# A fused pairwise-interaction tower: bias folding moved to VectorE, folding events spread, K loads released block by block

## The chip, the cores and the metric

One core of a Trainium2 chip. The metric is the device time of one launch in microseconds (us). Inputs lie in HBM in the layouts that the host gives them; the layout work is outside the time.

## The reference

For 1024 samples, 32 embedding tables are looked up (64 floats each). Every pair of fields (496 pairs) gives one number through a 64x64 matrix of its own; these numbers go through a linear layer to 256, are joined by 16 dense values, and pass a small tower.

```python
e = jnp.stack([tbl_0[ids[:, 0]], ..., tbl_31[ids[:, 31]]], axis=1)   # 1024 x 32 x 64
p = e[:, rows, :]; q = e[:, cols, :]                                  # rows, cols: all pairs i < j
pij = jnp.einsum('bpe,dpe,bpd->bp', p, kernel, q)
z = pij @ W.T + b                                                     # 1024 x 256
h = jnp.concatenate([z, dense_ctx], axis=1)
h = jnp.maximum(h @ W_top1 + b_top1, 0.0)
h = jnp.maximum(h @ W_top2 + b_top2, 0.0)
y = h @ W_top3
```

## The kernel before

All is float32. The batch is worked in five passes of 128, 256, 256, 256 and 128 rows. A pass takes 16 blocks; a block is two fields (128 columns) of the pass's rows. GpSimd gathers each block by indirect DMAs, two per tile of 128 rows, into one of 8 slots (`gathered`); it waits until the block 8 before has been transposed. TensorE transposes a block into the PSUM buffer `tp` and ScalarE copies it to `xt`. K, the pair matrices (8 MB), stays in SBUF as `kres`, 124 steps of 64 KB.

A macro is 4 steps (pass of 128 rows) or 2 steps (256 rows): TensorE multiplies K by the transposed fields into one of three PSUM buffers `t_ps` (line 368), VectorE multiplies the result elementwise by the other fields into `prod` (line 472), and, some macros later, TensorE sums over the embedding dimension with a selector matrix into `acc` (line 386). TensorE may start macro i only when VectorE is done with macro i - 3. There are 248 macros. Seven small copies of ScalarE (`mix`, recorded at line 487 as `mixed`) prepare operands for some steps; those for macro 2 are placed ahead of macro 0's end on ScalarE, behind the copies of the events before macro 0.

`W` and `W_top1` are multiplied with each other once (`w_eff`), so that the numbers of a pair go directly into the first layer of the tower, and the two biases likewise (`b_eff`). This folding is cut into events: ("w", 0) to ("w", 3) for the four quarters of the weights (line 342, two matmuls of 512 columns, recorded as four) and ("b", 0) for the biases (line 348). An event ("x", blocks) is the transposition of one or two blocks (line 337). All events share `tp`: an event's matmuls wait until ScalarE has stored the event before it. Their order is the list `EVENTS` (lines 134 to 137). `event_places()` walks through the macros with a rough clock of its own and places each event: before the macro that needs it, or ahead of (PRE) or behind (POST) a group of sums. Before macro 0 stand w0 x0 w1 x1 w2 x2 w3 x3; before macro 1 stand b and x4; x5, x6 and x7 stand before macros 2, 3 and 5; (8,9) is PRE and (10,11) POST at macro 6, (12,13) POST at macro 10. In the second pass, (20,21) is before macro 33, (22,23) before macro 38, (24,25) before macro 45.

SP issues the loads in this order: indices, identity, K chunks 0 and 1, the other indices, the selector, K chunks 2 to 11, the tower's weights. K chunks 2 to 5 each wait for a gathered block (`K_HELD`: 2, 4, 5 and 6); the others are issued one after the other behind them. ScalarE issues the loads of `W`, `W_top1` and the two biases. The tower (lines 404 to 443) runs at the end.

Of the kernel before, what the change touches and what calls it, by code (L numbers as in the profile page):

```python
# [8 lines left out]
ALU = mybir.AluOpType  # L9
ACT = mybir.ActivationFunctionType  # L10

FIELDS, DIM, BATCH, DENSE = 32, 64, 1024, 16
P = 128
BLOCKS = FIELDS // 2
C_OUT, H1, H2 = 256, 512, 256
# [43 lines left out]
NSTEPS = len(STEPS)  # L59
# [10 lines left out]
QUARTERS = 4  # L70
# [42 lines left out]
NB = NPASS * BLOCKS  # L113
GSLOTS = 8
# [16 lines left out]


SINGLES = 8
EVENTS = [e for n in range(QUARTERS) for e in (("w", n), ("x", (n,)))] + [("b", 0)]
EVENTS += [("x", (b,)) for b in range(QUARTERS, SINGLES)] + [("x", (b, b + 1)) for b in range(SINGLES, NB, 2)]
EVENT_OF = {b: e for e, (kind, bs) in enumerate(EVENTS) if kind == "x" for b in bs}
FOLDED = max(e for e, (kind, _) in enumerate(EVENTS) if kind != "x") + 1

# [58 lines left out]

K_CHUNKS = [(0, 4), (4, 8), (8, 16)] + [(s, min(s + 12, NSTEPS)) for s in range(16, NSTEPS, 12)]  # L200
K_CHUNK_OF = {s: c for c, (a, b) in enumerate(K_CHUNKS) for s in range(a, b)}
K_HELD = {2: 2, 3: 4, 4: 5, 5: 6}
TOWER_LOADS = 3


def build(nc, dense_t, ids, tables, w_pair, b_pair, w1, b1, w2, b2, w3, kres_in, ident_in, sel_in, out):
    ctx = ExitStack()
    with ctx:  # L208
        def sb(name, shape, dt=F32):
            return ctx.enter_context(nc.sbuf_tensor(name, shape, dt))  # L210

        def sem(name):
            return ctx.enter_context(nc.semaphore(name))

        xt = sb("xt", [P, BLOCKS, XT_ROWS])
        kres = sb("kres", [P, NSTEPS * P])
# [7 lines left out]
        b2_sb = sb("b2_sb", [P, H2 // P])  # L224
        b_eff = sb("b_eff", [P, H1 // P])
        b1_sb = sb("b1_sb", [P, H1 // P])
        bp_sb = sb("bp_sb", [P, C_OUT // P])
        ident = sb("ident", [P, P])
        sel = sb("sel", [P, 62])
        idx = sb("idx", [P, BATCH // P, FIELDS], I32)  # L230
# [3 lines left out]
        w1_sb = pij[:, 2:4, HALF:]  # L234
# [6 lines left out]
        acc = ctx.enter_context(nc.psum_tensor("acc", [P, 512], F32))  # L241
# [5 lines left out]
        ident_loaded = sem("ident_loaded")  # L247
        sel_in_sb = sem("sel_in_sb")
        idx_rest_in = sem("idx_rest_in")
        w_in = sem("w_in")  # L250
        bias_in = sem("bias_in")
        k_in = [sem(f"k_in{c}") for c in range(len(K_CHUNKS))]
        block_in = [sem(f"block_in{i}") for i in range(GSLOTS)]
        tp_filled = sem("tp_filled")
# [15 lines left out]
        @block.sync  # L270
        def _(sp):
            def load_k(c):
                a, b = K_CHUNKS[c]
                sp.dma_start(kres[:, a * P:b * P], kres_in[:, a * P:b * P]).then_inc(k_in[c], 16)

            def free_rows(x, g):
                return x[32 * g + FREE_ROW:32 * g + 32, QUARTERS - 1, :]

            ids_at = ids.rearrange("(t p) f -> p t f", p=P)
            sp.dma_start(idx[:, 0, :], ids_at[:, 0, :]).then_inc(idx_in, 16)  # L280
            sp.dma_start(ident[:], ident_in).then_inc(ident_loaded, 16)
            load_k(0)
            load_k(1)
            sp.dma_start(idx[:, 1:, :], ids_at[:, 1:, :]).then_inc(idx_rest_in, 16)
            sp.dma_start(sel[:], sel_in).then_inc(sel_in_sb, 16)
            for c in range(2, len(K_CHUNKS)):
                if c in K_HELD:
                    sp.wait_ge(block_in[K_HELD[c]], landed(K_HELD[c]))
                load_k(c)
            for dst, src in ((w2_sb[:], w2.rearrange("(c p) n -> p c n", p=P)), (w3_sb[:], w3), (b2_sb[:], b2)):  # L290
                sp.dma_start(dst, src).then_inc(tower_in, 16)
            sp.wait_ge(tp_stored, FOLDED)
            for g in range(4):
                row = C_OUT + FREE_ROWS * g
                sp.dma_start(free_rows(w_eff, g), w1[row:row + FREE_ROWS, :]).then_inc(w_eff_in, 16)
            for p in range(NPASS):
                sp.wait_ge(pij_ready, QUARTERS * (p + 1))
                rows = slice(PASS_AT[p], PASS_AT[p] + PASS_ROWS[p])
                for g in range(4):
                    sp.dma_start(free_rows(pij, g)[:, rows],  # L300
                                 dense_t[FREE_ROWS * g:FREE_ROWS * (g + 1), rows]).then_inc(dense_in[p], 16)
            sp.wait_ge(act_done, HALVES * (4 + 2 + 1))
            sp.dma_start(out, y_sb).then_inc(out_done, 16)
            sp.wait_ge(out_done, 16)
# [20 lines left out]
        def _(pe):  # L325
            def event(e):
                kind, what = EVENTS[e]
                if e:
                    pe.wait_ge(tp_stored, e)
                if kind == "x":  # L330
                    if what[0] == 0:
                        pe.wait_ge(ident_loaded, 16)
                    for n, b in enumerate(what):
                        pe.wait_ge(block_in[b % GSLOTS], landed(b))
                        for t in range(tiles_in(b)):
                            at = (n * tiles_in(b) + t) * P
                            mm = pe.transpose(tp[:, at:at + P], gathered[b % GSLOTS][:, t, :], ident[:])  # L337
                elif kind == "w":
                    if what == 0:
                        pe.wait_ge(w_in, 32)  # L340
                    for c in range(2):
                        mm = pe.matmul(tp[:], wp_sb[:, c, P * what:P * (what + 1)], w1_sb[:, c, :],  # L342
                                       start=(c == 0), stop=(c == 1))
                else:
                    pe.wait_ge(bias_in, 32)
                    for m in range(H1 // P):
                        for c in range(2):
                            mm = pe.matmul(tp[:, m:m + 1], w1_sb[:, c, P * m:P * (m + 1)], bp_sb[:, c:c + 1],  # L348
                                           start=(c == 0), stop=(c == 1))
                mm.then_inc(tp_filled, 1)  # L350

            seen = {"k": -1, "x": -1}
# [21 lines left out]
            def sum_over_e(g):  # L374
# [13 lines left out]
                                           start=(c == 0), stop=(c == 15 or first + s >= NSTEPS - 2))  # L388
                mm.then_inc(summed, 1)

            for i in range(NM):
                for e in EVENTS_BEFORE.get(i, ()):
                    event(e)
                products(i)
                for e in EVENTS_PRE.get(i, ()):
                    event(e)
                if i in SUMS_BEHIND:
                    if SUMS_BEHIND[i] == 0:
                        pe.wait_ge(sel_in_sb, 16)
                    sum_over_e(SUMS_BEHIND[i])  # L400
                for e in EVENTS_POST.get(i, ()):
                    event(e)
# [43 lines left out]
        def _(dve):  # L446
# [11 lines left out]
            def multiply(i):  # L458
# [14 lines left out]
                                                   ALU.mult)  # L473
                last.then_inc(prod_ready, 1)

            for i in range(NM):
                multiply(i)

        @block.scalar
        def _(act):  # L480
            act.dma_start(wp_sb, w_pair.rearrange("(c p) n -> p c n", p=P)).then_inc(w_in, 16)  # L481
            act.dma_start(w1_sb, w1[0:C_OUT, :].rearrange("(c p) n -> p c n", p=P)).then_inc(w_in, 16)
            act.dma_start(bp_sb[:], b_pair).then_inc(bias_in, 16)
            act.dma_start(b1_sb[:], b1).then_inc(bias_in, 16)

            def copy(dst, src):
                return nc.scalar.activation(dst, src, ACT.Copy)  # L487
# [1 line left out]
            def store(e):  # L489
                kind, what = EVENTS[e]  # L490
                act.wait_ge(tp_filled, e + 1)
                if kind == "x":
                    p, n, k = what[0] // BLOCKS, what[0] % BLOCKS, len(what)
                    if XT_AFTER[p] is not None:
                        act.wait_ge(prod_ready, last_macro(XT_AFTER[p]) + 1)
                    last = copy(xt[:, n:n + k, XT_AT[p]:XT_AT[p] + PASS_ROWS[p]],
                                tp[:, 0:k * PASS_ROWS[p]].rearrange("p (k n) -> p k n", k=k))
                elif kind == "w":
                    last = copy(w_eff[:, what, :], tp[:])
                else:  # L500
                    act.wait_ge(bias_in, 32)
                    for m in range(H1 // P):
                        last = nc.scalar.activation(b_eff[:, m:m + 1], tp[:, m:m + 1], ACT.Identity,  # L503
                                                    bias=b1_sb[:, m:m + 1])
                last.then_inc(tp_stored, 1)

            def mix(n):
# [38 lines left out]
                act.wait_ge(mm_done, n + 1)  # L546
                nc.scalar.activation(dst, banks[n % len(banks)], ACT.Relu, bias=bias).then_inc(act_done, 1)  # L547

            act.wait_ge(tp_stored, FOLDED)
            act.wait_ge(tower_in, 16 * TOWER_LOADS)  # L550
            for half in range(HALVES):
                for m in range(4):
# [12 lines left out]
def lay_out(inputs):  # L565
# [19 lines left out]
    def columns(x):  # L585
        return np.ascontiguousarray(x.reshape(-1, P).T)
# [1 line left out]
    return {  # L588
        "dense_t": np.ascontiguousarray(a["dense_ctx"].T), "ids": a["ids"],
        **{f"tbl_{f}": a[f"tbl_{f}"] for f in range(FIELDS)},  # L590
        "w_pair": w_pair, "b_pair": columns(a["L0_rec_b"]),
        "w1": a["W_top1"], "b1": columns(a["b_top1"]), "w2": a["W_top2"], "b2": columns(a["b_top2"]),
        "w3": columns(a["W_top3"]), "kres": kres.reshape(P, NSTEPS * P),
        "ident": np.eye(P, dtype=np.float32), "sel": sel,
    }
# [15 lines left out]
```

## Time and profile before

| | before |
|---|---|
| time, median of 3 runs | 447.61 us (447.46 to 449.6) |
| own time of the profiled execution | 449.07 us |
| its span, first to last instruction | 447.3 us |
| mean granted TensorE clock | 0.981 |

The profiled execution lies 1.46 us over the median; 1.77 us of its own time lie outside the span. PE is TensorE's matmuls, PEld its weight loads, DVE is VectorE, ACT ScalarE, POOL GpSimd, SP the engine that issues most loads. PEclk is the clock that TensorE was granted, in tenths of full speed (2.4 GHz). A number such as L368 is a line of the kernel; since a helper does ScalarE's copies, they all carry L487. "Idle before, releaser" is the time for which an engine stood still ahead of an instruction and what it had waited for.

### The profile page before, as it was taken

Reading aid. Unit: us, or ns where it says so; the run is one execution under the profiler, and the core shown is the slowest. Engines: PE = TensorE matmul, PEld = TensorE weight load, DVE = VectorE, ACT = ScalarE, POOL = GpSimd, SP = SyncE. Lnnn points to the kernel's source line nnn. Section 1 sums busy time; section 2 is a strip of 40 time slices with the busy share of each in tenths; the row PEclk is TensorE's granted clock in tenths of the full one; section 3 lists DMA queues with packets and bytes.
Section 4 is the critical chain, followed back from the end, with each engine's and each line's share of the span. In section 5 each row is a group of like instructions: output and inputs, shape, how many; then the busy total and the mean of one; then the engine's idle time right before and its main releaser. Section 6 shows DMA issues by size and latency. Waiting matters only on the chain.

```text
span 447.3 us, 11699 instructions
## 1 busy us (share of the span) xinstructions
PE 429.2 (96%) x5224; PEld 308.7 (69%) x5224; DVE 288.5 (64%) x268; ACT 95.8 (21%) x227; POOL 242.2 (54%) x260
## 2 busy tenths in 40 slices
PE   3689999999999999999999999999999999999997
PEld 1268999766777767777777667776667789975442
DVE  0034887777888787877777877777788888860000
ACT  1322215030030042300301333013105022202122
POOL 5777777777777777777777777777700000000000
PEclk9956999999999999999999999999999999999999
DMA  5498111111111111111111111111100000000000
GB/s 176 144 354 314 30 27 30 29 27 28 28 28 28 28 28 29 29 28 29 28 27 29 28 28 30 26 29 28 27 4 1 1 4 3 3 3 2 0 0 0
DMA packets 13155, 19.18 MB, mean 43 GB/s; under 512 B 6225, under 2 KB 6945, under 8 KB 13106
## 3 DMA queue, kind: packets, MB, share of 16 engines
q0 software_dynamic: 8192, 8.40, 9.4%
q1 hardware_dynamic: 4082, 8.99, 5.7%
q10 hardware_dynamic: 832, 1.05, 0.7%
q8 instruction: 41, 0.67, 0.6%
q14 instruction: 8, 0.07, 0.1%
HBM read 18.42 MB, written 0.00 MB: 41 GB/s over the span
## 4 chain that ended last, share of the span: by engine, by line
PE 96%; ACT 2%; DMA 1%; issue 0%; ACTq 0%
PE t_ps L368 53%; PE acc L386 26%; PE t_ps L412 9%; PE tp L337 5%; PE tp L342 2%; DMA pij<-w_dram 1%; ACT xt L487 1%; PE tp L348 1%; ACT w_eff L487 1%; PE t_ps L441 0%; ACT b_eff L503 0%; ACTq L208 0%; ACT kres L487 0%; ACTq L481 0%
## 5 line engine op out<-in xcount | busy, mean ns | idle before, releaser
L472 DVE TENSOR_TENSOR prod<-t_ps,xt 128x1024 f32<-128x1024 f32 (+1 forms) x248 | 270.8, 1148 | 103.1 <-PE t_ps L368 99.2
L318 POOL DMA_INDIRECT gathered<-tbl_dram,idx x256 | 242.0, 945 | 81.2 <-issue 76.5
L368 PE MATMUL t_ps<-xt,kres 64*128 64x256 f32 (+1 forms) x2480 | 240.2, 346 | 4.2 <-ACT xt L487 4.2
L368 PEld LDWEIGHTS t_ps<-xt,kres 64*128 64x128 f32 x2480 | 201.4, 192 | 40.0 <-issue 16.9
L386 PE MATMUL acc<-prod,sel 128*32 128x256 f32 (+1 forms) x2480 | 120.7, 339 | 0.0
L386 PEld LDWEIGHTS acc<-prod,sel 128*32 128x32 f32 x2480 | 69.6, 110 | 39.8 <-DVE prod L472 8.3
L487 ACT ACTIVATE xt<-tp 128x512 f32<-128x512 f32 (+2 forms) x44 | 21.2, 481 | 175.9 <-PE tp L337 175.8
L487 ACT ACTIVATE mixed<-xt 64x256 f32<-64x256 f32 (+2 forms) x140 | 55.3, 395 | 1.7
L487 ACT ACTIVATE pij<-acc 128x256 f32<-128x256 f32 (+1 forms) x20 | 6.8, 342 | 115.0 <-PE acc L386 115.0
L412 PE MATMUL t_ps<-pij,w_eff 128*128 128x512 f32 x64 | 28.0, 595 | 0.0
L337 PEld LDWEIGHTS tp<-ident,gathered 128*128 128x128 f32 x128 | 13.8, 142 | 20.4 <-issue 12.5
L337 PE MATMUL tp<-ident,gathered 128*128 128x128 f32 x128 | 24.2, 296 | 3.6 <-ACT w_eff L487 2.8
L472 DVE TENSOR_TENSOR prod<-t_ps,mixed 128x1024 f32<-128x1024 f32 (+1 forms) x20 | 20.1, 1004 | 9.0 <-issue 7.2
L412 PEld LDWEIGHTS t_ps<-pij,w_eff 128*128 128x128 f32 x64 | 12.0, 190 | 14.7 <-issue 14.5
L342 PE MATMUL tp<-pij 128*128 128x512 f32 x16 | 9.7, 739 | 7.5 <-DMA pij<-w_dram 6.4
L412 PE MATMUL t_ps<-kres,w_sb 128*128 128x512 f32 x32 | 13.9, 592 | 0.0
L547 ACT ACTIVATE kres<-t_ps,b_eff 128x512 f32<-128x512 f32 x8 | 5.5, 687 | 28.5 <-PE t_ps L412 28.5
L412 PEld LDWEIGHTS t_ps<-kres,w_sb 128*128 128x128 f32 x32 | 6.1, 190 | 7.7 <-issue 7.7
L342 PEld LDWEIGHTS tp<-pij 128*128 128x128 f32 x16 | 3.2, 223 | 10.6 <-DMA pij<-w_dram 6.4
L547 ACT ACTIVATE kres<-t_ps,b_sb 128x512 f32<-128x512 f32 x4 | 2.7, 687 | 11.0 <-PE t_ps L412 11.0
L487 ACT ACTIVATE w_eff<-tp 128x512 f32<-128x512 f32 x4 | 2.4, 597 | 12.1 <-PE tp L342 12.1
L348 PE MATMUL tp<-bp_sb,pij 128*128 128x1 f32 x16 | 2.5, 286 | 0.0
(10 smaller groups left out, 8.1 us busy)
## 6 DMA issues: line engine op xcount, KB each, us to landing
kres<-kres_dram SPq DMA_DIRECT2D x9, 768.0 KB, 8.7
gathered<-tbl_dram,idx POOLq DMA_INDIRECT x256, 2.4
pij<-w_pair_dram ACTq DMA_DIRECT2D x1, 512.0 KB, 4.1
pij<-w_dram ACTq DMA_DIRECT2D x1, 512.0 KB, 5.2
kres<-kres_dram SPq DMA_DIRECT2D x2, 256.0 KB, 5.7
kres<-kres_dram SPq DMA_DIRECT2D x1, 512.0 KB, 3.6
w_sb<-w_dram SPq DMA_DIRECT2D x1, 512.0 KB
pij<-dense_t_dram SPq DMA_DIRECT2D x12, 4.0 KB
```

The costliest lines, as they stand in the source:

```text
L318: pool.indirect_dma_start(out=gathered[b % GSLOTS][:, t, DIM * half:DIM * (half + 1)], out_offset=None, in_=tables[f], in_offset=bass.Indi ...
L337: mm = pe.transpose(tp[:, at:at + P], gathered[b % GSLOTS][:, t, :], ident[:])
L342: mm = pe.matmul(tp[:], wp_sb[:, c, P * what:P * (what + 1)], w1_sb[:, c, :], start=(c == 0), stop=(c == 1))
L348: mm = pe.matmul(tp[:, m:m + 1], w1_sb[:, c, P * m:P * (m + 1)], bp_sb[:, c:c + 1], start=(c == 0), stop=(c == 1))
L368: mm = pe.matmul(t_ps[:, i % TBUFS, h, s * rows:(s + 1) * rows], kres[64 * h:64 * h + 64, (first + s) * P:(first + s + 1) * P], xt[64 * h: ...
L386: mm = pe.matmul(acc[32 * col:32 * col + 32, 0:rows], sel[:, 30 - 2 * c:62 - 2 * c], prod[:, i % PRODS, h, s * rows:(s + 1) * rows], start ...
L412: mm = pe.matmul(banks[n % len(banks)], w, x, start=(k == 0), stop=(k == len(terms) - 1))
L472: last = nc.vector.tensor_tensor(to[:, :, s:s + at, :], t[:, :, s:s + at, :], factors(i, s, at), ALU.mult)
L487: return nc.scalar.activation(dst, src, ACT.Copy)
L547: nc.scalar.activation(dst, banks[n % len(banks)], ACT.Relu, bias=bias).then_inc(act_done, 1)
```

## The change

1. The list of events: w3 moves behind x4, w2 behind x2, and ("b", 0) is gone. The new order is w0 x0 w1 x1 x2 w2 x3 x4 w3 x5 ... Before macro 0 stand w0 x0 w1 x1 x2 w2 x3, before macro 1 x4, before macro 2 w3 and x5. `event_places()` then places (10,11) PRE of macro 10 (it was POST of 6), (14,15) POST of 14 (PRE), and (18,19) PRE of 29 (POST of 26); one group of mixing copies moves from macro 29 to 30. All others keep their places.
2. The biases: VectorE multiplies a transposed copy of `W_top1` (0.5 MB, laid out by the host) by the pair bias, broadcast to all partitions, reduces it along 256 columns and adds the first layer's bias, just before macro 40's multiplication. The loads for it go out from SP behind K, those of ScalarE for the biases are gone. ScalarE waits for the result before the tower.
3. K: the chunks are 4, 4 and then 12 steps each (4, 4, 8, then 12 before), and chunk c, for c from 2 to 9, waits until block c - 2 has landed.
4. TensorE waits for the identity matrix once, before everything; `WARM_UPS` is 0, so its loop issues nothing.

```diff
-EVENTS = [e for n in range(QUARTERS) for e in (("w", n), ("x", (n,)))] + [("b", 0)]
-EVENTS += [("x", (b,)) for b in range(QUARTERS, SINGLES)] + [("x", (b, b + 1)) for b in range(SINGLES, NB, 2)]
+EVENTS = [("w", 0), ("x", (0,)), ("w", 1), ("x", (1,)), ("x", (2,)), ("w", 2), ("x", (3,)), ("x", (4,)), ("w", 3)]
+EVENTS += [("x", (b,)) for b in range(5, SINGLES)] + [("x", (b, b + 1)) for b in range(SINGLES, NB, 2)]
...
-K_CHUNKS = [(0, 4), (4, 8), (8, 16)] + [(s, min(s + 12, NSTEPS)) for s in range(16, NSTEPS, 12)]
+K_CHUNKS = [(0, 4), (4, 8)] + [(s, min(s + 12, NSTEPS)) for s in range(8, NSTEPS, 12)]
...
-K_HELD = {2: 2, 3: 4, 4: 5, 5: 6}
+K_HELD = {c: c - 2 for c in range(2, 2 + GSLOTS)}
+WARM_UPS = 0
+FOLD_BIAS_AT = 40
...
+            for dst, src in ((w1t_sb[:], w1t.rearrange("p (m c) -> p m c", c=C_OUT)), (bp_sb[:], b_pair), (b1_sb[:], b1)):
+                sp.dma_start(dst, src).then_inc(bias_in, 16)
...
-                else:
-                    pe.wait_ge(bias_in, 32)
-                    for m in range(H1 // P):
-                        for c in range(2):
-                            mm = pe.matmul(tp[:, m:m + 1], w1_sb[:, c, P * m:P * (m + 1)], bp_sb[:, c:c + 1],
-                                           start=(c == 0), stop=(c == 1))
...
+            pe.wait_ge(ident_loaded, 16)
+            for _ in range(WARM_UPS):
+                pe.matmul(acc[:, 0:P], ident[:], ident[:], start=True, stop=True)
...
+            def fold_bias():
+                dve.wait_ge(bias_in, 48)
+                nc.vector.tensor_tensor(w1t_sb[:], w1t_sb[:], bp_sb[:].unsqueeze(1).to_broadcast([P, H1 // P, C_OUT]),
+                                        ALU.mult).then_inc(bias_steps, 1)
+                dve.wait_ge(bias_steps, 1)
+                nc.vector.tensor_reduce(b_fold[:], w1t_sb[:], mybir.AxisListType.X, ALU.add).then_inc(bias_steps, 1)
+                dve.wait_ge(bias_steps, 2)
+                nc.vector.tensor_tensor(b_eff[:], b_fold[:], b1_sb[:], ALU.add).then_inc(bias_steps, 1)
+
             for i in range(NM):
+                if i == FOLD_BIAS_AT:
+                    fold_bias()
                 multiply(i)
...
-            act.dma_start(bp_sb[:], b_pair).then_inc(bias_in, 16)
-            act.dma_start(b1_sb[:], b1).then_inc(bias_in, 16)
...
-                else:
-                    act.wait_ge(bias_in, 32)
-                    for m in range(H1 // P):
-                        last = nc.scalar.activation(b_eff[:, m:m + 1], tp[:, m:m + 1], ACT.Identity,
-                                                    bias=b1_sb[:, m:m + 1])
...
-            act.wait_ge(tp_stored, FOLDED)
+            act.wait_ge(bias_steps, 3)
```

## Rows read from the trace of the kernel before

**Rows 1.** The page: busy us of each engine, clock by slices.

```profile
PE 429.2 (96%) x5224; PEld 308.7 (69%) x5224; DVE 288.5 (64%) x268; ACT 95.8 (21%) x227; POOL 242.2 (54%) x260
...
PEclk9956999999999999999999999999999999999999
```

**Rows 2.** Table by stretch: busy us (instructions), clock, DMA share, GB/s.

```profile
11.50:22.90 11.40, 8.06 (x32) 3.48 (x32) 0.00 (x0) 3.86 (x11) 8.59 (x10) 1.00 0.48 141
...
24.50:41.00 16.50, 14.04 (x105) 12.10 (x104) 6.25 (x7) 4.09 (x15) 12.54 (x14) 0.50 1.02 397
...
41.50:60.00 18.50, 18.50 (x407) 17.02 (x410) 13.38 (x16) 3.96 (x12) 14.16 (x15) 1.00 0.22 49
```

**Rows 3.** Chain that ended last, 0 to 62 us: start, us, what.

```profile
6.42 3.80 PE tp L342 x4
...
18.31 2.00 PE tp L342 x4
...
20.98 0.34 PE tp L337
...
21.77 1.16 PE t_ps L368 x16
22.93 2.44 PE tp L348 x16
...
26.16 0.49 PE tp L337
...
27.10 2.08 PE t_ps L368 x16
...
37.44 3.78 PE t_ps L368 x32
41.22 0.37 PE tp L337 x2
...
43.85 3.77 PE t_ps L368 x64
```

**Rows 4.** Timeline of ScalarE, 21 to 24 us.

```profile
21.66 2.33 ACT L487 ACTIVATE mixed<-xt 64x128 f32<-64x128 f32 x7
```

**Rows 5.** SP's K issues, and gathers' us to landing: from 26.5 and 50 us.

```profile
12.59 13.75 SPq L274 DMA_DIRECT2D kres<-kres_dram  x10
...
gathered<-tbl_dram,idx POOLq DMA_INDIRECT x2, 5.7
...
gathered<-tbl_dram,idx POOLq DMA_INDIRECT x1, 2.5
```

**Rows 6.** Timeline of GpSimd: last gathers of blocks 9, 21, 23, 25.

```profile
27.80 0.94 POOL L318 DMA_INDIRECT gathered<-tbl_dram,idx  x1 [0.30 <-issue]
...
72.78 0.94 POOL L318 DMA_INDIRECT gathered<-tbl_dram,idx  x1 [0.30 <-issue]
...
82.78 0.94 POOL L318 DMA_INDIRECT gathered<-tbl_dram,idx  x1 [0.30 <-issue]
...
92.76 0.94 POOL L318 DMA_INDIRECT gathered<-tbl_dram,idx  x1 [0.30 <-issue]
```

**Rows 7.** Timeline of TensorE: transposes of (20,21), (22,23), (24,25), and products between.

```profile
81.14 0.66 PE L337 MATMUL tp<-ident,gathered 128*128 128x128 f32 x4
...
90.95 0.66 PE L337 MATMUL tp<-ident,gathered 128*128 128x128 f32 x4
...
97.81 2.86 PE L368 MATMUL t_ps<-xt,kres 64*128 64x256 f32 x24
100.60 0.66 PE L337 MATMUL tp<-ident,gathered 128*128 128x128 f32 x4
```

**Rows 8.** VectorE: two groups by shape, whole span; timeline row of macros 38 to 41.

```profile
L472 DVE TENSOR_TENSOR prod<-t_ps,xt 128x1024 f32<-128x1024 f32 x216 | 251.0, 1217 | 71.1 <-PE t_ps L368 71.1
L472 DVE TENSOR_TENSOR prod<-t_ps,xt 128x512 f32<-128x512 f32 x32 | 20.9, 683 | 32.0 <-PE t_ps L368 28.1 <-issue 3.9
...
93.47 4.62 DVE L472 TENSOR_TENSOR prod<-t_ps,xt 128x1024 f32<-128x1024 f32 x4 [2.25 <-PE t_ps L368]
```

More of the change, by code:

```diff
@@ L196, with build @@
     MIX_AT.setdefault(at, []).append(n)
-K_CHUNKS = [(0, 4), (4, 8), (8, 16)] + [(s, min(s + 12, NSTEPS)) for s in range(16, NSTEPS, 12)]
+K_CHUNKS = [(0, 4), (4, 8)] + [(s, min(s + 12, NSTEPS)) for s in range(8, NSTEPS, 12)]
 K_CHUNK_OF = {s: c for c, (a, b) in enumerate(K_CHUNKS) for s in range(a, b)}
-K_HELD = {2: 2, 3: 4, 4: 5, 5: 6}
+K_HELD = {c: c - 2 for c in range(2, 2 + GSLOTS)}
+WARM_UPS = 0
+FOLD_BIAS_AT = 40
 TOWER_LOADS = 3
-def build(nc, dense_t, ids, tables, w_pair, b_pair, w1, b1, w2, b2, w3, kres_in, ident_in, sel_in, out):
+def build(nc, dense_t, ids, tables, w_pair, b_pair, w1, w1t, b1, w2, b2, w3, kres_in, ident_in, sel_in, out):
     ctx = ExitStack()
@@ L226, in build @@
         b1_sb = sb("b1_sb", [P, H1 // P])
-        bp_sb = sb("bp_sb", [P, C_OUT // P])
+        w1t_sb = sb("w1t_sb", [P, H1 // P, C_OUT])
+        bp_sb = sb("bp_sb", [P, C_OUT])
+        b_fold = sb("b_fold", [P, H1 // P])
         ident = sb("ident", [P, P])
@@ L251, in build @@
         bias_in = sem("bias_in")
+        bias_steps = sem("bias_steps")
         k_in = [sem(f"k_in{c}") for c in range(len(K_CHUNKS))]
@@ L330, in event @@
                 if kind == "x":
-                    if what[0] == 0:
-                        pe.wait_ge(ident_loaded, 16)
                     for n, b in enumerate(what):
@@ L337, in event @@
                             mm = pe.transpose(tp[:, at:at + P], gathered[b % GSLOTS][:, t, :], ident[:])
-                elif kind == "w":
+                else:
                     if what == 0:
@@ L497, in store @@
                                 tp[:, 0:k * PASS_ROWS[p]].rearrange("p (k n) -> p k n", k=k))
-                elif kind == "w":
+                else:
                     last = copy(w_eff[:, what, :], tp[:])
-                else:
-                    act.wait_ge(bias_in, 32)
-                    for m in range(H1 // P):
-                        last = nc.scalar.activation(b_eff[:, m:m + 1], tp[:, m:m + 1], ACT.Identity,
-                                                    bias=b1_sb[:, m:m + 1])
                 last.then_inc(tp_stored, 1)
@@ L590, in lay_out @@
         **{f"tbl_{f}": a[f"tbl_{f}"] for f in range(FIELDS)},
-        "w_pair": w_pair, "b_pair": columns(a["L0_rec_b"]),
-        "w1": a["W_top1"], "b1": columns(a["b_top1"]), "w2": a["W_top2"], "b2": columns(a["b_top2"]),
+        "w_pair": w_pair, "b_pair": np.broadcast_to(a["L0_rec_b"].reshape(1, -1), (P, C_OUT)),
+        "w1": a["W_top1"],
+        "w1t": a["W_top1"][:C_OUT].T.reshape(H1 // P, P, C_OUT).transpose(1, 0, 2).reshape(P, -1), "b1": columns(a["b_top1"]), "w2": a["W_top2"], "b2": columns(a["b_top2"]),
         "w3": columns(a["W_top3"]), "kres": kres.reshape(P, NSTEPS * P),
@@ L607 @@
     build(nc, d["dense_t"], d["ids"], [d[f"tbl_{f}"] for f in range(FIELDS)], d["w_pair"], d["b_pair"], d["w1"],
-          d["b1"], d["w2"], d["b2"], d["w3"], d["kres"], d["ident"], d["sel"], out)
+          d["w1t"], d["b1"], d["w2"], d["b2"], d["w3"], d["kres"], d["ident"], d["sel"], out)
     r = run_bass_kernel_spmd(nc, [arrays], core_ids=[0])
```

## Prediction

> **What bounds the kernel now.** I read the page's busy shares first: TensorE is busy 96% of the span; VectorE is busy 64%, ScalarE 21% and GpSimd 54% [rows 1]. So a microsecond comes out only where TensorE waits or runs at half rate. The 40 slices show where that is: PEclk reads 5 for about a slice and a half near the start [rows 1]. The table by stretch makes it exact: granted 1.00 from 11.5 to 22.9 us, 0.50 from 24.5 to 41.0 us, 1.00 from 41.5 us on [rows 2]. Those are the levels 1.2 and 2.4 GHz. Ahead of the fall TensorE had done one macro of products (1.16 us) and then 16 one-column matmuls of the bias event, 2.44 us by the chain, and was about to wait for ScalarE; ahead of the rise it had worked 3.78 us without a gap on two macros [rows 3].
>
> The third view is the chain up to 62 us. Until the first macro at 21.77 us it is a relay on the one PSUM buffer `tp`: an event's matmuls, ScalarE's copy, the next event's matmuls. After 41.22 us it is TensorE almost alone.
>
> The fourth view is GpSimd's list of gathers. It never keeps TensorE waiting now, but it runs at its own pace (0.94 us each and 0.30 us between) and its last gathers for blocks 21, 23 and 25 start at 72.78, 82.78 and 92.76 us [rows 6].
>
> **Part 1: the bias event leaves TensorE.** Now: macro 0 ends at 22.93, 2.44 of matmuls, 0.79 more for ScalarE's turn, and x4's transposes start at 26.16 us [rows 3], so 3.2 us. It isn't all won, for ScalarE is late next: its seven mixing copies start behind x3's copy and take 2.33 us [rows 4], and x4's copy queues behind them.
>
> **Part 2: w3 moves from before macro 0 to before macro 2.** Its turn, 2.00 of matmuls and the rest for ScalarE's copy, costs 2.67 us (18.31 to 20.98) [rows 3]. x3's transposes then start at 18.31 and macro 0 at 19.10, ending 20.26. Mixing starts at 21.66 - 2.67 = 18.99 and ends 21.32; x4's copy and the step to the macro take 0.43 (the relay of 0.79 from 20.98 to 21.77 less the 0.36 of transposes), so macro 1 starts at 21.75 instead of 27.10: 5.35 us ahead. w3 itself costs the same 2.67 us there if the clock is full: macro 1 to 22.91, w3 with its copy to 25.58, x5's relay 0.79 (20.98 to 21.77), macro 2 from 26.37. Blocks 0 to 4 are gathered in time for this (below), so the order of events costs nothing else. The placing code moves three later events, (10,11), (14,15) and (18,19), by a few steps; their transposes (0.37, 0.66 us) lie on TensorE in either place, so nothing.
>
> **Part 3: the clock.** Without the bias event TensorE has no stretch of empty work: its longest idle time up to macro 2 is the 1.1 us behind the mixing. I take it that the clock stays up. Then macro 2 ends 27.53, x6's relay 0.79 and macros 3 and 4 at 0.94 to 1.16 each (64 matmuls of four macros took 3.77 [rows 3]) end at about 30.4, x7's relay and macros 5 and 6 end at 33.25. Event (8,9) started at 41.22 [rows 3]: 7.97 us ahead. Of these, 2.6 come from the clock, the rest from parts 1 and 2. The Trainium skill, "TensorE: Matmul & The Clock Gate", Part 1, says that the throttled state is the default and activity releases it. By that rule the fall near 24 us belongs to the poor work of the bias event, as the rows here suggest; how much activity the new order needs, no row decides.
>
> **Part 4: K.** Chunk c now waits for block c-2, for eight chunks, instead of four chunks held and the rest issued together. Before, the first held chunk was issued at 12.59, and the DMA engines then ran at a share of 1.02 and 397 GB/s from 24.5 to 41.0 us [rows 2, 5]. A gather landed in 2.5 us at 50 us, but in 5.7 us inside that stretch [rows 5]. After, K flows from about 8 us on, beside the gathers of blocks 1 to 7. At 3.5 to 4.4 us to land (a guess between 2.5 and 5.7, as one chunk is in flight at a time) blocks 2, 3, 4 and 5 land by 14.7, 17.2, 19.7 and 22.2 us; they are wanted at 14.95, 18.3, 20.3 and 25.6. Block 9's last gather starts at 27.80 [rows 6], beside the last chunks and the new 0.6 MB: landed at 33.5, wanted at 33.25, which costs 0.25 us (0 to 1). Each K chunk is issued more than 15 us ahead of its macro. SP holds nothing else behind these waits but the tower's weights, which are not read until 400 us. The two tiny bias loads leave ScalarE's queue ahead of its table load; the first copy waits for w0's matmuls until 10.2 us [rows 3], so nothing.
>
> So TensorE is 7.7 us ahead at about 41 us if all holds.
>
> **Part 5: the gathers cap it.** GpSimd isn't faster. Its pace is set from the start by its own 1.25 us a gather. Landing takes 2.5 us [rows 5], so blocks 21, 23 and 25 are there at 75.28, 85.28 and 95.26 us. TensorE took them up at 81.14, 90.95 and 100.60 [rows 7]: slacks of 5.86, 5.67 and 5.34 us. I made this difference for all 44 transpose events by last gather and first transpose; these three are the smallest. A lead of 7.7 us runs into it: TensorE waits 1.8 us at block 21 and 0.2 us at block 23, and 5.67 us are left.
>
> **Part 6: VectorE's fold, before macro 40.** One 128x1024 multiply, one 128x1024 reduction to 128x4, one 128x4 add, each waiting for the one before. A 128x1024 `tensor_tensor` takes 1.217 us [rows 8]. No row shows a reduction: bounds are 0.68 (the half-size group) and 2.43 (two of full size); I take 1.2, as it reads as many elements as the multiply. The add: between 0 and 0.68, I take 0.2. Together 2.6 us (1.9 to 4.3). The Trainium skill, "VectorE: DVE Perf Modes", Rules for kernel authors, warns that `tensor_reduce` runs at the single rate and calls it the slowest operation; by its 0.96 GHz, 1024 elements are an estimated 1.07 us, which changes the sum by 0.1.
>
> What hides it: VectorE's slack in the burst. Macros 38 to 41 start on it at 93.47 and take 1.155 each; TensorE does macros 42 to 44 from 97.81 to 100.67, and each needs the product of three macros before [rows 7, 8]. With the fold at 95.78, macro 40's product comes at 99.6, 41's at 100.7. Macro 43 could start at 98.75 and waits 0.85, macro 44 another 0.2: 1.05 us lost (0.4 to 2.8). Behind the fold on VectorE stand only these multiplications; behind them TensorE, and GpSimd has slack. This loss comes after block 23's cap and ahead of block 25, so it is not hidden by the former, and 5.67 - 1.05 = 4.62 stays under the latter's 5.34.
>
> **Sum.** 447.3 - 4.62 = 442.7 span; the profiled execution's own time is 449.07, 1.77 outside the span: 444.45 us. The median of the runs is 447.61, 1.46 shorter than the profiled one. If that difference lies in the first 40 us, the cap absorbs it, since the gathers count from the start; if it lies elsewhere the result is 443.0. I take 444.5.
>
> **Rivals.**
> A. The clock falls as early as the wait for the mixing (near 20.6 us) and stays low. For it: TensorE is busy little there; in the old kernel it stayed at 0.50 through six macros with relays between them [rows 2, 3]. Then macro 1 2.08, w3 3.80 (as w0 at 6.42, 3.80 against 2.00), macros at 1.89 to 2.08: event (8,9) starts at about 40.6, a lead of 0.6, less 1.05 for the fold: 449.5 against the profiled 449.07, no change. But macro 1 and w3 would be 5.9 us of work without a gap, and 3.78 us of such raised the clock at 41.2. If it rises behind w3 the lead at (8,9) is about 5.2, less 1.05: 444.9, beside the forecast.
> B. The wait for block 21 lets the clock fall: 1.8 us of idle time, then 0.66 us of transposes and the wait for their copy [rows 7]. One rise needs 3.8 us of dense work at half rate, so 1.9 us are lost: 5.86 - 1.9 - 1.05 = 2.9, giving 446.2.
> C. The fold hides entirely: the cap at block 25 remains, 447.3 - 5.34 + 1.77 = 443.7.
> D. The gathers don't cap (they land or start sooner than read): 7.7 - 1.05, giving 442.4.
> E. Slower: B's fall, but lasting as long as the old stretch, 17 us, now over dense work. It costs 8.5 us, so 5.86 - 8.5 - 1.05 = -3.7: 452.8. It ends slower than before from about 14 us of half clock on. Against it: the rise after 3.78 dense us.
>
> **Chances.** Forecast (with the rise behind w3) 0.50, C 0.12, D 0.04, B 0.18, A 0.12, E 0.04. The measurement can tell about 0.5% (2.2 us) from no change. Faster by more than that, below 445.4: forecast, C and D, 0.66; within: A and B, 0.30; slower 0.04. The range 442.8 to 447.2 holds forecast, C and B; it takes in the fold's 0.4 to 2.8 and the 1.46.
>
> **What would show it.** Right: macro 1 near 21.8 us, clock 1.00 between 24 and 41, the first sums near 33.5 instead of 41.6, an idle time of TensorE released by a gather's DMA near 73 to 75 us, the transposes of block 23 near 85.3, three VectorE operations of 2.6 us together near 90, a TensorE wait of about 1 us on VectorE behind them. Wrong: PEclk at 0.5 anywhere after 21 us; transposes of blocks 2 or 3 waiting for a DMA; a reduction well over 1.2 us; no wait for gathers near 75 us.

## The result and the profile after

The changed kernel ran 20 times: median 446.7 us (444.32 to 448.74), beside a kernel before at 449.48 us (447.44 to 450.98, 20 runs). The ratio is 0.9945, 95% interval 0.9929 to 0.9962. So it is faster by 0.55%, and 446.7 lies within the forecast's range of 442.8 to 447.2. But the forecast was 444.5, which is 1.1% below 449.48, and only half of that came. Its profiled execution took 446.58 us, span 444.8, against 449.07 and 447.3: 2.5 us less, where the forecast's sum from the same 449.07 had 4.6.

The page of the changed kernel: busy times, then the granted clock by slices.

```profile
PE 426.6 (96%) x5208; PEld 303.8 (68%) x5208; DVE 290.8 (65%) x271; ACT 95.1 (21%) x223; POOL 242.5 (55%) x260
...
PEclk9879999999999999999999999999999999999999
```

TensorE has lost 2.6 us of busy time, VectorE gained 2.3. The clock still falls (rows 1 had the digits 5 and 6, here 8 and 7). The table by stretch, columns as in rows 2, places it:

```profile
6.50:10.30 3.80, 3.75 (x4) 1.17 (x4) 0.00 (x0) 0.00 (x0) 2.89 (x4) 1.00 0.68 139
11.80:17.00 5.20, 4.00 (x6) 1.45 (x6) 0.00 (x0) 0.97 (x3) 3.98 (x5) 1.00 0.78 269
...
18.00:27.00 9.00, 7.40 (x38) 4.45 (x36) 1.31 (x3) 3.41 (x10) 6.87 (x8) 0.50 0.95 339
...
28.50:60.00 31.50, 29.57 (x580) 26.04 (x580) 21.10 (x25) 7.94 (x24) 23.65 (x26) 1.00 0.47 149
```

Recorded half clock from about 18.0 to 28.2 us instead of 24.1 to 41.2. The chain that ended last (start, us, what) shows what that does to each piece; it answers to rows 3.

```profile
6.54 3.76 PE tp L349 x4
...
10.97 0.49 PE tp L344
...
11.81 3.35 PE tp L349 x4
...
17.23 3.09 PE tp L349 x4
...
21.92 2.08 PE t_ps L369 x16
...
24.86 2.08 PE t_ps L369 x16
26.94 2.58 PE tp L349 x4
...
30.99 1.16 PE t_ps L369 x16
...
37.56 0.37 PE tp L344 x2
```

Macro 0 starts at 21.92, no earlier than before (21.77), though w3 is no longer in front of it: w1 took 3.35 and w2 3.09 us instead of 2.00. These are two different losses. The table gives 1.00 for w0 and w1 alike, but by the durations the low clock of w0 lasted into w1: its first two matmuls took 1.87 us (11.81 to 13.68), the last two 1.47, against 1.00 a pair at full clock. So the clock came up late, inside w1, and fell at about 18.0, inside w2. In the kernel before it was up when w1 began (11.58). Event (8,9) starts at 37.56 against 41.22: a lead of 3.66 us, where the forecast had 7.97 (7.7 after 0.25 for block 9). The difference, piece by piece against the forecast's own walk: 2.82 us up to macro 0 (0.12 the later start, 1.35 w1, 1.09 w2, 0.3 for two transposes at 0.49 instead of 0.34), 0.29 between macros 0 and 1, 0.92 macro 1, 0.58 w3; less 0.31 by which macros 2 to 6 went better than summed. That makes 4.30 of 4.31.

Later, the timeline of VectorE (start, us, engine, line, operation) has the fold:

```profile
92.06 1.22 DVE L482 TENSOR_TENSOR w1t_sb<-w1t_sb,bp_sb 128x1024 f32<-128x1024 f32 x1
93.31 1.22 DVE L485 TENSOR_REDUCE b_fold<-w1t_sb 128x4 f32<-128x1024 f32 x1
94.56 0.16 DVE L487 TENSOR_TENSOR b_eff<-b_fold,b_sb 128x4 f32<-128x4 f32 x1
```

and that of TensorE the loss behind it:

```profile
88.60 3.73 PE L369 MATMUL t_ps<-xt,kres 64*128 64x256 f32 x32 [0.69 <-ACT xt L500]
92.25 1.93 PE L387 MATMUL acc<-prod,sel 128*32 128x256 f32 x32
94.12 1.13 PE L369 MATMUL t_ps<-xt,kres 64*128 64x256 f32 x8
95.92 2.27 PE L369 MATMUL t_ps<-xt,kres 64*128 64x256 f32 x16 [0.66 <-DVE prod L476]
98.11 0.66 PE L344 MATMUL tp<-ident,gathered 128*128 128x128 f32 x4
```

From macro 38's start to block 24's transposes it is 9.51 us here and was 8.31 (92.29 to 100.60): 1.20 us lost. 3.66 less 1.20 is 2.46, and the span is 2.5 shorter. No wait of TensorE for a gather is in this trace.

The 20 executions fall in groups by the mean clock of each: five at 0.996 to 1.000 with spans of 442.5 to 443.2, ten at 0.988 or 0.989 with 444.1 to 446.5, five at 0.984 or 0.985 with 445.8 to 446.9. The forecast's span was 442.7: that of the first five, a quarter of the runs.

### The profile page after: what moved, and what is told of

It is laid out like the page before. It is cut to its first block, busy times and chain, and to the rows that moved or that the text cites. A ratio compares the mean times of both kernels' runs of the same rounds, so it can differ in the third digit from the quotient of the medians.

```text
span 444.8 us, 11662 instructions
## 1 busy us (share of the span) xinstructions
PE 426.6 (96%) x5208; PEld 303.8 (68%) x5208; DVE 290.8 (65%) x271; ACT 95.1 (21%) x223; POOL 242.5 (55%) x260
## 3 DMA queue, kind: packets, MB, share of 16 engines
q10 hardware_dynamic: 544, 1.05, 0.7%
## 4 chain that ended last, share of the span: by engine, by line
PE 95%; ACT 2%; DMA 1%; DVE 1%; issue 1%; ACTq 0%
PE t_ps L369 52%; PE acc L387 26%; PE t_ps L416 9%; PE tp L344 5%; PE tp L349 3%; DMA pij<-w_dram 1%; ACT xt L500 1%; DVE prod L476 1%; ACT w_eff L500 1%; PE t_ps L445 0%; DVE b_fold L485 0%; DVE w1t_sb L482 0%; ACTq L212 0%; ACT kres L500 0%; ACTq L496 0%
## 5 line engine op out<-in xcount | busy, mean ns | idle before, releaser
L369 PE MATMUL t_ps<-xt,kres 64*128 64x256 f32 (+1 forms) x2480 | 237.3, 342 | 4.9 <-ACT xt L500 3.8
L369 PEld LDWEIGHTS t_ps<-xt,kres 64*128 64x128 f32 x2480 | 198.0, 189 | 41.2 <-issue 16.9
L344 PE MATMUL tp<-ident,gathered 128*128 128x128 f32 x128 | 24.1, 295 | 3.1 <-ACT w_eff L500 2.8
L349 PE MATMUL tp<-pij 128*128 128x512 f32 x16 | 12.8, 946 | 7.3 <-DMA pij<-w_dram 6.5
L349 PEld LDWEIGHTS tp<-pij 128*128 128x128 f32 x16 | 4.2, 290 | 11.5 <-issue 10.3
L445 PE MATMUL t_ps<-kres,w_sb 128*1 128x512 f32 x8 | 1.9, 591 | 0.0
```

Source lines behind the costliest of these rows:

```text
L369: mm = pe.matmul(t_ps[:, i % TBUFS, h, s * rows:(s + 1) * rows], kres[64 * h:64 * h + 64, (first + s) * P:(first + s + 1) * P], xt[64 * h: ...
L445: mm = pe.matmul(banks[half][32 * half:32 * half + 1, :], w3_sb[:, c:c + 1], h2[:, c, half * HALF:(half + 1) * HALF], start=(c == 0), stop ...
```

## The experiments

**First: is it the clock, and is it idle time that lets it fall?** The filler kernel adds matmuls of a tile of ones that nothing reads. They stand only where TensorE waits anyway; its first sums overwrite `acc`.

```diff
+FILL_START = 12
...
+            def fill(n):
+                for _ in range(n):
+                    pe.matmul(acc[:, 0:P], ones[:], ones[:], start=True, stop=True)
+            pe.wait_ge(ones_set, 1)
+            fill(FILL_START)
...
                 for e in EVENTS_BEFORE.get(i, ()):
                     event(e)
+                    if i <= 5:
+                        fill(4 if i == 1 else 2 if EVENTS[e][0] == "w" else 1)
...
+            nc.vector.memset(ones[:], 1.0).then_inc(ones_set, 1)
```

> The changed kernel with filler matmuls (128x128 of ones into acc, nothing reads them): 12 while TensorE waits for the first weights, then one or two behind each event before macro 6, where TensorE waits for ScalarE anyway, four during the mixing copies. Theory 1 (the clock falls because TensorE is idle in the relay, and the gathers cap what a full clock wins): granted clock above 0.995 in the profile, w0 in about 2.0 us instead of 3.8, event (8,9) at about 32 to 34 us, then a wait of TensorE for the gathers of block 21 until about 75.3 us, span 442.3 to 443.2, time 444.0 to 445.0 with a spread below 1 us, ratio to before about 0.989 to 0.991. Rival 2 (the clock falls for another reason, not idle time): clock still below 0.99, time 446 to 449 as the changed kernel. Rival 3 (the clock stays up but the gathers are no cap): about 440.6.

445.06 us median (444.33 to 445.89, 6 runs), ratio 0.9925 (0.9900 to 0.9951). The clock was higher (0.992 to 0.996), yet it fell once more. TensorE's timeline shows where:

```profile
6.60 2.22 PE L351 MATMUL tp<-pij 128*128 128x512 f32 x4
...
16.04 0.30 PE L346 MATMUL tp<-ident,gathered 128*128 128x128 f32 x1 [2.61 <-DMA gathered<-tbl_dram,idx]
...
16.70 3.14 PE L351 MATMUL tp<-pij 128*128 128x512 f32 x4
```

w0 takes 2.22 us instead of 3.8. Then TensorE waits 2.61 us for block 2, and w2 behind that wait takes 3.14. Block 2's last gather was issued at 10.20 and took 5.70 us. Neither theory had this wait; it makes K a suspect, since its chunk 2 is now on the way beside these gathers. The median is just over theory 1's 444.0 to 445.0 and the spread 1.6 us instead of under 1; rival 2's 446 to 449 did not occur.

**The parts.** Three kernels that undo or do one part: the fold alone (old order without the bias event, old K), the old K in the changed kernel, the old order in the changed kernel.

```diff
-K_CHUNKS = [(0, 4), (4, 8)] + [(s, min(s + 12, NSTEPS)) for s in range(8, NSTEPS, 12)]
-K_HELD = {c: c - 2 for c in range(2, 2 + GSLOTS)}
+K_CHUNKS = [(0, 4), (4, 8), (8, 16)] + [(s, min(s + 12, NSTEPS)) for s in range(16, NSTEPS, 12)]
+K_HELD = {2: 2, 3: 4, 4: 5, 5: 6}
```
```diff
-EVENTS = [("w", 0), ("x", (0,)), ("w", 1), ("x", (1,)), ("x", (2,)), ("w", 2), ("x", (3,)), ("x", (4,)), ("w", 3)]
-EVENTS += [("x", (b,)) for b in range(5, SINGLES)] + [("x", (b, b + 1)) for b in range(SINGLES, NB, 2)]
+EVENTS = [e for n in range(QUARTERS) for e in (("w", n), ("x", (n,)))]
+EVENTS += [("x", (b,)) for b in range(QUARTERS, SINGLES)] + [("x", (b, b + 1)) for b in range(SINGLES, NB, 2)]
```

> One part alone: the bias fold on VectorE before macro 40, events in the old order without the bias event, K chunks and waits as before. Theory 1: macro 1 starts at about 24.4 instead of 27.1 us where the clock is the same, 1.2 us are lost at macro 43, so 1.5 us won: about 447.5 to 448 where the clock falls, and 444.5 (the cap) where it stays up. Rival (the order of events and K are what wins): no gain, 449 or more, since the fold's 1.2 us eat it.

446.92 us median (445.5 to 447.93, 12 runs), ratio 0.9955 (0.9931 to 0.9979). The rival (no gain) falls, and in the chain macro 1 starts at 24.65 us (expected 24.4, before 27.10). The gain was more than the 1.5 us expected: all 12 runs had a fallen clock (0.988 to 0.992), for which 447.5 to 448 was expected; six came there and six at 445.5 to 446.2.

> The changed kernel with the old K chunks and the old waits for them. Theory 1: K has nothing on the path; same spread as the changed kernel, 444.3 to 448.7, median within 1 us of 446.7. Rival 4 (K beside the gathers is what delays blocks and lets the clock fall): median 1.5 to 2 us below the changed kernel. Rival 5 (K let go earlier helps, the old burst until 42 us delays blocks 8 and 9): slower than the changed kernel by 1 us or more, and a wait for a gather at about 33 to 37 us.

445.18 us (444.71 to 446.88, 6 runs), ratio 0.9929 (0.9902 to 0.9955). That is 1.5 us below the changed kernel's median: more than theory 1 allowed and what rival 4 asked for, but the intervals of the two ratios overlap, so both kernels were run again (below).

> The changed kernel with the events in the old order (w3 and x3 before macro 0), no bias event on TensorE, new K. Theory 1: the order alone moves 2.67 us of w3 from one place to another and wins nothing by itself, at most through the mixing copies being under w3; the time is within 1 us of the changed kernel's median, either way by the clock. Rival (spreading is the gain): 2 us or more slower than the changed kernel.

445.97 us (445.9 to 447.83, 7 runs), ratio 0.9951 (0.9927 to 0.9975), within the 1 us expected. Undoing the order costs nothing that can be seen.

**The cap.** Fillers and old K together, then the same without four gathers.

> The filler kernel with the old K chunks and waits. Theory 1b (in the filler kernel early K beside the gathers made TensorE wait 2.6 us for block 2, and the clock fell behind that wait): no wait for block 2's gather, w2 in 2.0 us, granted clock 1.00 (0.999 or more) throughout, event (8,9) at about 31.5 to 32.5 us, so a lead of 9 us or more over before; then TensorE waits 2 to 3 us for block 21's gather, whose transposes start at 75.0 to 75.3 us; block 23's at 85.0 to 85.3; about 1.2 us lost behind the fold; span 442.4 to 442.9, time 444.2 to 444.7. Rival 3 (no cap by gathers): 447.3 - 9 + 1.2 = 439.5 span, 441.3 time, and (20,21) near 72. Rival 6 (K has no part in it): w2 at half clock again, time as the filler kernel, up to 445.9.

444.38 us (444.3 to 444.85, 4 runs), ratio 0.9894 (0.9852 to 0.9936). The profiled execution's table by stretch has the clock at 1.00 throughout, even past a wait of 2.27 us for block 9 (the other three runs have a mean of 0.996, so in them it did not stay up throughout, against the 0.999 expected):

```profile
8.70:31.00 22.30, 19.79 (x168) 14.24 (x168) 6.76 (x9) 8.58 (x25) 16.89 (x18) 1.00 0.63 216
31.00:34.00 3.00, 0.73 (x8) 0.39 (x5) 1.88 (x3) 0.56 (x2) 2.09 (x4) 1.00 1.03 397
34.00:60.00 26.00, 25.19 (x539) 23.01 (x542) 17.62 (x20) 4.59 (x14) 19.73 (x21) 1.00 0.51 164
```

and TensorE's timeline has the waits:

```profile
6.71 1.95 PE L351 MATMUL tp<-pij 128*128 128x512 f32 x4 [0.77 <-DMA pij<-w_dram]
...
14.11 1.98 PE L351 MATMUL tp<-pij 128*128 128x512 f32 x4
...
33.83 0.33 PE L346 MATMUL tp<-ident,gathered 128*128 128x128 f32 x1 [2.27 <-DMA gathered<-tbl_dram,idx]
...
43.22 0.33 PE L346 MATMUL tp<-ident,gathered 128*128 128x128 f32 x1 [0.81 <-DMA gathered<-tbl_dram,idx]
...
74.82 0.75 PE L346 MATMUL tp<-ident,gathered 128*128 128x128 f32 x4
```

w2 in 1.98 us and no wait for block 2: as theory 1b has it. Block 8's transposes at 31.24 are 9.98 us ahead of before. The cap is there, but it bites first where K's burst still runs (blocks 9 and 13, not 21), so that block 21 is met at 74.82, about when it lands.

```diff
-    return sum(32 * tiles_in(i) for i in range(b % GSLOTS, b + 1, GSLOTS))
+    return sum(32 * tiles_in(i) for i in range(b % GSLOTS, b + 1, GSLOTS) if i not in (8, 9))
...
-                for t in range(tiles_in(b)):
+                for t in range(tiles_in(b) if b not in (8, 9) else 0):
```

> The same without the gathers of blocks 8 and 9 (four indirect DMAs; TensorE transposes what blocks 0 and 1 left in those slots, so the output is another one). Every later gather starts up to 5 us earlier and nothing else is taken off the path. Cap theory: no wait for block 21, the lead of 9 us at (8,9) lives to the end less 1.2 for the fold: span about 439 to 439.8, time 440.8 to 441.6, some 3 to 3.5 us less than with all gathers. Rival 3 (no cap): the same time as with all gathers.

440.5 us (440.24 to 441.02, 4 runs), ratio 0.9809 (0.9767 to 0.9851). 3.9 us less, a little more than the 3 to 3.5 expected, for four gathers that are no work of TensorE's. The gathers are the cap: shown. Its wait table has none for a gather on TensorE. (The wait for block 9 goes with block 9's own gathers; the rest goes because the later ones start earlier.)

> The filler kernel with old K, and VectorE's bias fold behind its last multiplication instead of before macro 40. Theory: the 1.2 us behind macro 42 go, but block 25's gather caps the lead at about 5.4 us: span 441.7 to 442.0, time 443.5 to 443.8, so 0.6 to 0.9 us below the kernel with the fold at 40. Rival (the fold's stall is absorbed by a later wait anyway): no difference. Rival (late fold delays the tower): ScalarE starts the first layer's outputs 1 to 2.6 us later, TensorE waits at the seventh bank, time up.

```diff
             for i in range(NM):
-                if i == FOLD_BIAS_AT:
-                    fold_bias()
                 multiply(i)
+            fold_bias()
```

443.71 us (443.6 to 444.99, 4 runs), ratio 0.9885 (0.9841 to 0.9930): 0.67 us below the kernel with the fold at macro 40, within the expected 0.6 to 0.9. The chain now goes through block 25's last gather, and the fold lies beside the tower's first matmuls:

```profile
92.60 2.45 DMA gathered<-tbl_dram,idx
...
95.10 0.45 PE tp L346 x2
```

This has the lowest median of the complete kernels of the study: 5.7 us below the kernel before beside it, and 3.0 us below the changed kernel's. All its four spans are 441.8 or 441.9 us, also that of the run at 444.99; with the fold at macro 40 they were 442.3 to 442.7.

> The changed kernel without fillers, with old K and with the fold behind the last multiplication: two parts undone that were found to cost. Theory: the runs with a fallen clock gain the full 1.2 us of the fold over the changed kernel with old K (444.7 to 446.9, median 445.2), the runs with a full clock only 0.7: 443.6 to 445.7, median about 444.2. Rival (fold costs nothing where the gathers cap): no difference to that kernel in its fast runs.

445.19 us (443.58 to 445.67, 4 runs), ratio 0.9898 (0.9852 to 0.9943). The median is 1 us above the 444.2 expected, since only one run kept the full clock. It has 443.58, below all full-clock runs of this kernel with the fold at macro 40 (444.71 to 445.17), so the rival finds no support, though in a single run. The three at 0.988 have 445.0 to 445.7, at the upper end of what was expected.

**K, and the clock alone.**

> The changed kernel once more, beside the next one on the same chip. Theory 1b (K beside the first gathers lets them land in 5 us and more, and adds waits in which the clock falls): runs between 444.3 and 448.8 with most at 446 to 448.7, median about 446.7. Rival 6 (K has no part): the same distribution as the next kernel.

446.66 us (444.39 to 447.18, 10 runs), ratio 0.9934 (0.9912 to 0.9956).

> The changed kernel with the old K chunks and waits once more. Theory 1b: median 445.2, 1 to 1.5 us below the changed kernel beside it, none above 447.5. Rival 6: a median within 0.5 us of it.

445.71 us (444.78 to 448.35, 12 runs), ratio 0.9938 (0.9917 to 0.9958). The median is 0.95 us lower, the ratios are alike, and one run is at 448.35, where none was expected above 447.5. All runs together have a mean of 446.53 us with the new K (30 runs) and 445.78 with the old (18): this points to a small cost of the new K, but it is near the noise and not established. It isn't in the runs with a mean clock of 0.996 or more: seven of the new K lie at 444.32 to 444.98, and six of the old at 444.71 to 445.17.

The profiled execution of this kernel (the changed one with old K) is the one trace without fillers at a mean clock of 1.00, and it has the forecast's cap. Its chain:

```profile
11.86 3.79 PE tp L349 x4
...
34.91 0.37 PE tp L344 x2
...
82.56 3.47 DMA gathered<-tbl_dram,idx
...
86.07 0.45 PE tp L344 x2
...
87.20 1.16 PE t_ps L369 x8
```

TensorE is 6.31 us ahead at (8,9), and waits for block 23's last gather between the transposes of blocks 22 and 23. That gather took 3.47 us to land, where the forecast took 2.5. Macro 38 starts 5.09 us ahead of before (92.29), where the forecast had 5.67 left; less 1.20 for the fold that is the span of 443.4. And w1 ran at half rate here too, in 3.79 us: a mean clock of 1.00 does not rule out the late rise.

> K alone: the kernel before with the new K chunks and waits, bias event and order as they were. Theory 1b: the relay of w events hides most of the slower landing (block 2 is wanted at 17.6 us and lands near 15.7), but the clock's fall stays with the bias event: within 0.5 us of before, median 449.2 to 450.0. Rival 5 (early K is worth something since it frees the DMA engines before 42 us): 1 us or more below before, through earlier landings of blocks 8 to 13; nothing in before waits for them, so none expected.

449.55 us (447.52 to 451.28, 12 runs), ratio 0.9999 (0.9979 to 1.0020). K alone is worth nothing there. In its chain w1 took 3.79 us as well, with the old order and the bias event in place.

> The clock alone: the kernel before (bias event on TensorE, old order, old K) with the filler matmuls: 12 at the start, two behind each w event, one behind each x event before macro 6, three among the bias event's matmuls and three behind them. Theory 1 (what the clock costs is about as much as the gathers let one win): clock 0.995 or more, lead at block 13 up to 6.4 us, no fold of VectorE in the way, so the gathers of block 25 cap it at 5.4: span 441.8 to 442.5, time 443.6 to 444.3, as good as the changed kernel's best runs or better, although no part of the change is in it. Rival (moving the biases off TensorE is what wins): 447 or more.

```diff
                     for m in range(H1 // P):
                         for c in range(2):
                             mm = pe.matmul(tp[:, m:m + 1], w1_sb[:, c, P * m:P * (m + 1)], bp_sb[:, c:c + 1],
                                            start=(c == 0), stop=(c == 1))
+                        if m < 3:
+                            fill(1)
```

446.48 us (444.69 to 446.79, 8 runs), ratio 0.9932 (0.9908 to 0.9957). The clock was up (0.996 to 1.000) and the gain is that of the whole change, but not the 443.6 to 444.3 expected. The chain names the reason:

```profile
32.60 6.67 DMA gathered<-tbl_dram,idx
...
39.31 0.33 PE tp L346
```

In the old list (10,11) stands POST of macro 6. With the clock up TensorE comes there at 36.5 and waits 2.46 us for block 11, whose gather takes 6.67 us beside K. The lead is then 4 us, and the span 443.4. Since 12 fillers stand ahead of w0 and others in the relay, no run tells apart what each of them gives.

## Why the prediction was wrong, step by step

**Part 3, the clock, failed.** It said "I take it that the clock stays up". In the profiled execution w1 and w2 ran mostly at half rate by their durations, and so did macros 0 and 1 and part of w3. (8,9) came 3.66 us ahead instead of 7.97. In 15 of the 20 runs the mean clock was 0.984 to 0.989. Two things were missed. The relay's waits are short (0.37 and 0.69 us), but TensorE was busy for only 8.06 of 11.4 us there [rows 2], and whether the clock holds through that differs from run to run. With the waits filled and no wait for block 2, the mean clock was 0.996 or more in all 12 runs of three kernels. That it is the idle time that lets the clock fall rests on these. And w1's full rate was taken as sure, from one trace. In the traces without fillers the clock was up when w1 began in three (2.00 us: before, the fold alone, the first one with old K) and came up inside or behind w1 in six (3.35 to 3.79), the kernel before with the new K among them; so this loss of up to 1.8 us is not the change's doing. Rival A had nearly the right place for the fall and too small a chance; its version with the rise inside or behind w3 was priced at 444.9, since it had the fall only at 20.6 us. The fall came at 18.0 and cost w2 too, and w1's late rise was in no rival.

The granted clock was no help for the start: the table above gives 1.00 from 6.5 to 10.3 us while w0 took 3.76 us, against 1.95 where fillers ran ahead of it. The Trainium skill, "TensorE: Matmul & The Clock Gate", Seeing it yourself, warns that the clock events of a trace can be unreliable and should be cross-checked; by that rule, the trace agrees: durations of one and the same matmul are the better reading.

**Part 1 held, and so did part 2 where the clock was up.** Macro 1 starts 2.45 us earlier in the fold-only kernel at like clock. Taking the bias event away gives most of what the whole change gives: 0.9955 against 0.9945. That spreading the events wins nothing by itself agrees with 0.9951 for the old order.

**The moved later events were costed at nothing, and that was wrong once the clock is up.** The step counted only TensorE's work. In the old place block 11's gather took 2.46 us of lead away; in the new place, at macro 10, TensorE waited at most 0.1 us for it (0.53 us for the two transposes at 39.74 with fillers and old K, against 0.44). At the fallen clock neither place waits, so this changes nothing in most runs.

**Part 4, K, was mis-sized.** "3.5 to 4.4 us to land" was 5.4 in the changed kernel for the gather issued at 10.2 us and 5.70 with fillers. At the fallen clock TensorE came to block 2 at 16.54, too late to notice; in the forecast's own timeline (14.95) it would have waited 0.8 us. The Trainium skill, "DMA: Bandwidth & Descriptors", Issuing engines are not separate DMA queues, says that loads of all issuing engines share the same 16 DMA engines and interleave; by that rule a gather beside K can take longer to land, and the trace agrees: 2.45 and 3.47 us in the two chains behind K's loads, 5.4 to 6.67 beside K. The row of the changed kernel's DMA issues for the gather at 10.2 us (the last number is us to landing):

```profile
gathered<-tbl_dram,idx POOLq DMA_INDIRECT x1, 5.4
```

On the changed kernel as a whole the cost can't be told from none.

**Part 5, the cap, held nearly in size, but most runs do not reach it.** Five of 20 runs end at 442.5 to 443.2, where the forecast had 442.7; none of them was traced. In the traced full-clock run with old K the cap leaves 5.09 us instead of 5.67, and without four gathers the span is 438.5. Which block sets it depends on K: 9 and 13, or 11, in K's burst; 25 with the fold out of the way, where 2.45 us to land and a lead of 5.4 are what the forecast had.

**Part 6, the fold, held.** 2.58 us forecast as 2.6 (1.22, 1.22, 0.16), and 1.20 us lost, forecast as 1.05. Where the cap binds, moving it wins only 0.67, as 5.34 and 4.62 said. The reduction took 1.22 us; the prediction's other estimate for it, 1.07, was low.

**Rivals.** B and E, a fall of the clock at the wait for block 21, were not seen; in the traced full-clock run the waits at blocks 21 and 23 were about 0.3 us, not 1.8, so the case that B and E priced did not arise. B's price for a fall, 1.9 us, came from one row; in the filler kernel the fall behind the wait for block 2 cost w2 1.1 us. With fillers the clock stayed at 1.00 over a wait of 2.27 us at 31.5 us and fell after one of 2.61 us at 13.4 us. It isn't the work around them alone: the kernel with the late fold, alike up to there, fell after two shorter waits, and 64 matmuls took 3.59 us instead of 1.96:

```profile
31.93 0.30 PE L346 MATMUL tp<-ident,gathered 128*128 128x128 f32 x1 [0.66 <-DMA gathered<-tbl_dram,idx]
33.50 0.33 PE L346 MATMUL tp<-ident,gathered 128*128 128x128 f32 x1 [1.27 <-DMA gathered<-tbl_dram,idx]
33.76 3.59 PE L389 MATMUL acc<-prod,sel 128*32 128x128 f32 x64
```

C's case, no loss to the fold, is the kernel with the late fold: 443.71 against the 443.7 given. D fell.

**Luck.** That 446.7 lies in the range owes nothing to the sum. The range reached up to 447.2 to take in rival B, which did not happen, and the median comes from the changed kernel's runs with a fallen clock.

**Open.** What decides, from run to run, when the clock comes up at w1 and how far it falls in the first 30 us; and whether early K costs anything in the runs with a fallen clock.

## What to carry to other kernels

A part that only makes a bound engine run earlier is worth no more than the slowest supply behind it: list, for every block, when it lands and when it is taken up, with landing times from the stretch in which it lands, before adding up gains. Where an engine works in short pieces between waits, put the chance that its clock falls into the sum from the start, and read the clock from the durations of like matmuls. Traces of one kernel can differ in this; take more than one before a full-rate piece is called sure. A wait on a relay can be filled with work that nobody reads; here that cost nothing on the path.

## What was not expected

Filling idle time of TensorE alone, with nothing of the change, gave 0.9932 of the time before. A gather's issue on GpSimd, 0.94 us behind the first one in all the traces, took 1.56 us beside VectorE's fold in the changed kernel and 1.62 with fillers:

```profile
92.53 1.56 POOL L327 DMA_INDIRECT gathered<-tbl_dram,idx  x1 [0.30 <-issue]
```

In the other traces with the fold at macro 40 it took 1.11 to 1.53 us, but in the changed kernel's second trace none was over 0.97. The reduction of 1024 elements cost just what the multiply did. And the kernel before has three levels of its own in the 54 runs beside the experiments, near 447.5, 449.0 to 449.9 and 451.0: the median of three runs that stood at the beginning was from the lowest.
